# Writing out the tile loops of two expert stages, and moving a copy between two activation passes

**Trace summary.** How to read it: one execution, slowest core, us unless ns; L and a number is a source line. 1 busy time by engine, 2 the same in 40 slices (tenths; PEclk the granted TensorE clock), 3 DMA queues, 4 the chain that set the end, 5 groups by cost and what they waited for, 6 DMA issues and landing times. The chain is left out here.

```text
span 1071.8 us, 23396 instructions
## 1 busy us (share of the span) xinstructions
PE 944.4 (88%) x6116; PEld 830.2 (77%) x6117; DVE 623.5 (58%) x1357; ACT 523.5 (49%) x952; POOL 388.8 (36%) x360
## 2 busy tenths in 40 slices
PE   7899999989499989999898467999669999999994
PEld 6457789989388868888788356999658888898884
DVE  7834556788356656565554366678735555555542
ACT  5233544453066656565564145554336545655631
POOL 3110002166335555445343322246515334324421
PEclk9999999999699999999999789999879999999998
DMA  9900011322846776757555390612446444434221
GB/s 368 363 1 1 20 40 35 113 78 87 270 148 161 232 233 182 203 146 241 139 165 148 94 392 1 217 58 87 126 172 192 117 115 142 107 79 136 40 38 26
DMA packets 82896, 147.70 MB, mean 138 GB/s; under 512 B 7697, under 2 KB 66449, under 8 KB 78737
## 3 DMA queue, kind: packets, MB, share of 16 engines
q1 hardware_dynamic: 57008, 115.42, 30.4%
q0 software_dynamic: 14016, 19.41, 10.2%
q10 hardware_dynamic: 11808, 12.10, 4.0%
HBM read 119.21 MB, written 27.69 MB: 137 GB/s over the span
## 5 line engine op out<-in xcount | busy, mean ns | idle before, releaser
L1765 PE MATMUL PS<-w2hi,hThi 128*128 (+1 forms) x608 | 179.9, 296 | 1.2 <-issue 1.1
L1767 PE MATMUL PS<-w2hi,hTlo 128*128 (+1 forms) x608 | 173.2, 285 | 0.0
L1766 PE MATMUL PS<-w2lo,hThi 128*128 (+1 forms) x608 | 173.2, 285 | 0.0
L1403 DVE TENSOR_TENSOR hrow<-PS,b_bc 128x512 f32<-128x512 f32 x152 | 101.4, 688 | 79.9 <-PE PS L1740 45.2
L1738 PE MATMUL PS<-w1hi,xThi 128*128 (+1 forms) x312 | 132.5, 425 | 13.8 <-DVE xTlo L1376 9.3
L1550 PE MATMUL PS<-Xhi,Uhi 128*128 128x256 f32 x512 | 130.0, 292 | 11.9 <-ACT Uhi L677 7.8
L1059 DVE TENSOR_TENSOR Ulo<-AT,Uhi 128x1024 fp32r<-128x1024 f32 x86 | 105.0, 1227 | 53.6 <-ACT Uhi L677 53.2
L573 POOL TENSOR_TENSOR w2lo<-raw,w2hi 128x1024 f32 (+1 forms) x44 | 108.0, 2517 | 61.8 <-issue 40.2
L1551 PE MATMUL PS<-Xlo,Uhi 128*128 128x256 f32 x512 | 125.1, 282 | 0.0
L1740 PE MATMUL PS<-w1hi,xTlo 128*128 (+1 forms) x312 | 125.0, 401 | 0.0
L1739 PE MATMUL PS<-w1lo,xThi 128*128 (+1 forms) x312 | 124.6, 399 | 0.0
(11 more groups left out here) (203 smaller groups left out, 1809.4 us busy)
## 6 DMA issues: line engine op xcount, KB each, us to landing
raw<-in_L_ffn_W_dram SPq DMA_DIRECT2D x48, 1024.0 KB, 4.9
AT<-in_adj_dram SPq DMA_DIRECT2D x32, 1024.0 KB, 14.8
b_bc<-in_L_ffn_b_dram SPq DMA_DIRECT2D x24, 512.0 KB, 5.6
xg<-xs_d ACTq DMA_DIRECT2D x82, 144.0 KB
R<-in_x_dram SPq DMA_DIRECT2D x8, 512.0 KB, 4.1
xs_d<-dummy SPq DMA_DIRECT2D x26, 144.0 KB, 2.8
b_bc<-in_L_ffn_b_dram SPq DMA_DIRECT2D x24, 128.0 KB, 5.9
out_dram<-R SPq DMA_DIRECT2D x16, 128.0 KB, 1.7
```

Of the source, the lines that this page charges most:

```text
L1403: dve.tensor_tensor(hrow[:, b * BANK:(b + 1) * BANK], PS[:, H_PS[b], :], bias, ALU.add).then_inc(S(f"h_biased{l}"), 1)
L1765: pe.matmul(yp, hThi[:, k, :], hi, start=(k == 0), stop=False)
L1766: pe.matmul(yp, hThi[:, k, :], lo, start=False, stop=False)
L1767: ins = pe.matmul(yp, hTlo[:, k, :], hi, start=False, stop=(k == HC - 1))
```

**Timings so far.**

| what | value |
|---|---|
| median of 3 runs | 1072.4 us (1071.42 to 1079.01) |
| the profiled execution: its time, its span | 1073.51 us, 1071.8 us |
| PE, PEld busy in the span | 944.4 us (88%), 830.2 us (77%) |
| DVE, ACT, POOL busy | 623.5, 523.5, 388.8 us |
| first expert stage, about 290 to 600 us: PE busy in 320:560 | 224.5 of 240 us |
| second expert stage, about 790 to 1060 us: PE busy in 800:1040 | 232.2 of 240 us |
| granted clock in 360:400, 560:600, 960:1000, 1000:1040 | 0.96 each |
| granted clock in the other 40-us stretches of 320:560 and 800:960 | 1.00 |
| DMA share of 320:560, by stretch of 40 us | 0.64, 0.77, 0.68, 0.60, 0.64, 0.61 |
| DMA share of 800:1040 | 0.59, 0.43, 0.44, 0.41, 0.43, 0.23 |
| instruction queues q8 and q14 | 0.51 and 0.26 MB |

**Reference program.**

```python
x = x + gnn0(layernorm(x), adj)          # D^-1/2 A D^-1/2 @ (x @ W), twice
x = x + ffn0(layernorm(x))               # 16 experts, top 2, relu
x = x + gnn1(layernorm(x), adj)
x = x + ffn1(layernorm(x))               # 8 experts, top 2, gelu
# one expert e of ffn0, for the tokens that chose it:
h = relu(x @ W1[e] + b1[e])              # 256 -> 1024
y = h @ W2[e] + b2[e]                    # 1024 -> 256
out = sum over the two chosen e of gate[e] * y
```

**Change tried.** The loop over the sure tiles is written out in Python on PE, ACT, DVE and POOL, with no loop left and the table value of the next tile carried from each tile to the one after (`seen`). The pairs that aren't sure are nested: each pair's branch holds its two tiles and the test of the next pair. And ScalarE's x_hi (with its copy of the side columns) goes between the two activation passes of a tile instead of behind them. The loop of the weight loads on the SP queue stays.

```diff
@@ act, tile
                     for b in range(HB):
+                        if b == HB - 1:
+                            x_hi(t + 1, 1 - odd)
                         act.wait_ge(S(f"h_biased{l}"), HB * t + b + 1)
                         act.activation(hrow[:, b * BANK:(b + 1) * BANK], hrow[:, b * BANK:(b + 1) * BANK],
                                        func, scale=gate_col[:, odd:odd + 1] if l == 0 else 1.0).then_inc(S(f"h_act{l}"), 1)
-                    x_hi(t + 1, 1 - odd)
                     seen = (look(act, l, t + 1), (e, opens)) if ahead else None
@@ pe, experts (act, dve and pool in the same way; pool carries no seen)
-                for n in range(2 * PEEL[l]):
-                    seen = tile(1 + n // 2, n % 2, seen=seen)
-                with pe.Fori(1 + PEEL[l], SURE[l] // 2, 2) as first_pair:
-                    seen = None
-                    for n in range(4):
-                        seen = tile(first_pair + n // 2, n % 2, seen=seen, ahead=n < 3)
-
-                with pe.Fori(0, RUNS[l]) as r:
-                    run_used = pe.value_load(table[0:1, 1, ds(r * (2 * RUN) + SURE[l], 1)], min_val=0, max_val=1)
-                    with pe.If(run_used == 1):
-                        with pe.Fori(0, RUN) as i:
-                            pair = r * RUN + SURE[l] // 2 + i
-                            used = pe.value_load(table[0:1, 1, ds(pair * 2, 1)], min_val=0, max_val=1)
-                            with pe.If(used == 1):
-                                seen = None
-                                for odd in range(2):
-                                    seen = tile(pair, odd, seen=seen, ahead=odd == 0)
-                            pe.nop()
+                for t in range(2, SURE[l]):
+                    seen = tile(t // 2, t % 2, seen=seen, ahead=True)
+
+                def more(pair, seen):
+
+                    if pair == SURE[l] // 2 + RUN * RUNS[l]:
+                        return
+                    used = pe.value_load(table[0:1, 1, 2 * pair:2 * pair + 1], min_val=0, max_val=1)
+                    with pe.If(used == 1):
+                        for odd in range(2):
+                            seen = tile(pair, odd, seen=seen, ahead=True)
+                        more(pair + 1, seen)
                     pe.nop()
 
+                more(SURE[l] // 2, seen)
                 pair = pe.value_load(last[0:1, l:l + 1], min_val=SURE[l] // 2 - 1, max_val=SURE[l] // 2 + RUN * RUNS[l] - 1)
```

More of the change, by code:

```diff
@@ L37, in moe_gnn_kernel @@
     assert all(s % 2 == 0 for s in SURE)
-    PEEL = [(s // 2 - 1) % 2 for s in SURE]
     RUN = 2
@@ L595, in expert_moves, with more @@
                 pool.wait_ge(S("routed"), l + 1)
-                for n in range(2 * PEEL[l]):
-                    tile(1 + n // 2, n % 2)
-                with pool.Fori(1 + PEEL[l], SURE[l] // 2, 2) as first_pair:
-                    for n in range(4):
[L600 to L605, removed]
-                            pair = r * RUN + SURE[l] // 2 + i
-                            used = pool.value_load(table[0:1, 1, ds(pair * 2, 1)], min_val=0, max_val=1)
-                            with pool.If(used == 1):
-                                for odd in range(2):
-                                    tile(pair, odd)
-                            pool.nop()
+                for t in range(2, SURE[l]):
+                    tile(t // 2, t % 2)
+                def more(pair):
+                    if pair == SURE[l] // 2 + RUN * RUNS[l]:
+                        return
+                    used = pool.value_load(table[0:1, 1, 2 * pair:2 * pair + 1], min_val=0, max_val=1)
+                    with pool.If(used == 1):
+                        for odd in range(2):
+                            tile(pair, odd)
+                        more(pair + 1)
                     pool.nop()
+                more(SURE[l] // 2)
                 pair = pool.value_load(last[0:1, l:l + 1], min_val=SURE[l] // 2 - 1, max_val=SURE[l] // 2 + RUN * RUNS[l] - 1)
@@ L970, in experts @@
                 seen = None
-                for n in range(2 * PEEL[l]):
-                    seen = tile(1 + n // 2, n % 2, seen=seen)
-                with act.Fori(1 + PEEL[l], SURE[l] // 2, 2) as first_pair:
-                    seen = None
-                    for n in range(4):
-                        seen = tile(first_pair + n // 2, n % 2, seen=seen, ahead=n < 3)
[L978 to L984, removed]
-                                seen = None
-                                for odd in range(2):
-                                    seen = tile(pair, odd, seen=seen, ahead=odd == 0)
-                            act.nop()
+                for t in range(2, SURE[l]):
+                    seen = tile(t // 2, t % 2, seen=seen, ahead=True)
+                def more(pair, seen):
+                    if pair == SURE[l] // 2 + RUN * RUNS[l]:
+                        return
+                    used = act.value_load(table[0:1, 1, 2 * pair:2 * pair + 1], min_val=0, max_val=1)
+                    with act.If(used == 1):
+                        for odd in range(2):
+                            seen = tile(pair, odd, seen=seen, ahead=True)
+                        more(pair + 1, seen)
                     act.nop()
+                more(SURE[l] // 2, seen)
                 pair = act.value_load(last[0:1, l:l + 1], min_val=SURE[l] // 2 - 1, max_val=SURE[l] // 2 + RUN * RUNS[l] - 1)
@@ L1427, in experts, with more @@
                 seen = None
[L1428 to L1445, removed]
+                for t in range(2, SURE[l]):
+                    seen = tile(t // 2, t % 2, seen=seen, ahead=True)
+                def more(pair, seen):
+                    if pair == SURE[l] // 2 + RUN * RUNS[l]:
+                        return
+                    used = dve.value_load(table[0:1, 1, 2 * pair:2 * pair + 1], min_val=0, max_val=1)
+                    with dve.If(used == 1):
+                        for odd in range(2):
+                            seen = tile(pair, odd, seen=seen, ahead=True)
+                        more(pair + 1, seen)
                     dve.nop()
+                more(SURE[l] // 2, seen)
                 pair = dve.value_load(last[0:1, l:l + 1], min_val=SURE[l] // 2 - 1, max_val=SURE[l] // 2 + RUN * RUNS[l] - 1)
```

**Predicted.** TensorE was taken to set the pace in both expert stages; 11.3 us of issue idle time, 6 us of waits and 5 us of clock, about 22 us in sum, gave 1050 us, between 1038 and 1066.

**Outcome.** Faster: a run takes 3.0% less time than it did.

The changed kernel takes 1043.25 us (median of 4 runs, 1039.74 to 1044.56) against 1074.63 us before (median of 4, 1071.42 to 1079.01): a ratio of 0.970, 95% interval 0.9654 to 0.9747, some 31 us faster. The profiled execution took 1044.56 us, its span is 1042.8 us.

A forecast was written before the change was run, and what follows sets the result against it.

The forecast's parts named there:

- Idle time of TensorE under "issue": Before a tile's first instruction in both expert stages: 14.3 us gone, less about 3 us for remaining jumps.
- That looks like the sequencer fetching code again behind a jump: Where TensorE's tile loops turn: code fetched again, up to 2.03 us at a time, as reason for the 14.3 us.
- Half of the waits for xTlo and the activated rows: TensorE's waits in both expert stages, from ScalarE and VectorE turning the same loops: perhaps 6 of 11.7 us goes.
- The moved x_hi ... I count it as nothing: On ScalarE: shortens the xTlo wait, puts about the same time before the second activation pass; counted as nothing.
- The clock, 5 of 6.4 us: TensorE slower behind a turn's gap: four 40-us stretches at granted clock 0.96, 1.6 us each; 5 us taken back.
- The rival: Straight code fetched late stalls TensorE 1 to 2 us every second tile, about 1100 us; chance 0.06 for slower by over 1%.

**Why the prediction was right, and one term of it was not.**

The prediction was 1050 us, between 1038 and 1066, by a sum of about 22 us; measured were 1043.25 us and 31 us. Direction, place and most of the sum held; one term was wrong, and the mechanism given for another was.

**Main cause, as measured: the control flow of the tile loops, about 25 us.** With loops written out and pairs nested, but x_hi (the copy that makes the high half of the next tile's x on ScalarE) where it was, the kernel took 1050.33 us against 1075.96, 25.6 us less. By the medians half of it, 12.9 us, is in the 12 extra tiles, where branches of a run, an inner loop and a pair follow each other; the other half, 12.7 us (1063.25 us with only the sure tiles written out), is in the sure tiles. In the stages of single traces the same steps are 8.7 and 15.0 us, so the halves are rough. With x_hi moved the control flow is worth 24.3 us (1067.59 to 1043.25), which two steps share: 10.8 us with the loops of ScalarE, VectorE and GpSimd written out and TensorE's kept, 13.6 us with TensorE's written out too. The moved x_hi comes on top with 7 to 8 us; 25.6 and 7.1 make 32.7 us, against the 1075.96 us of the kernel before beside these runs, where the result itself has 31.4.

**Idle time of TensorE under "issue", 14.3 us less 3, taken as TensorE's own: held.** Not all of the 14.3 us stands before a tile's first transpose, as the prediction has it: 12.9 us do, in gaps of up to 2.8 us and not 2.03, 1.1 us stand before the last `down` and 0.3 before an `up`. The sum is right all the same, for in the changed kernel 2.7 us are left, all of them before the last `down` of a stage. With TensorE alone left in its loops the kernel took 1056.81 us, 13.6 us more than changed; in the trace's two stages it is 10.0 us. Forecast were 11.3, and one part of it shows directly: in that run TensorE sat idle under issue before that transpose for 10.4 us in the whole span, in the changed kernel not at all.

**"That looks like the sequencer fetching code again behind a jump": this step failed.** The instruction queue that carries TensorE's code moved 0.51 MB with loops, whether the other engines looped or not, and 0.98 MB written out; a loop that fetched its four tiles at each turn would have moved nearly as much as the straight code. Between 350 and 600 us, where most of the first stage's turns and its eight extra tiles lie, the kernel before moved one block of 16 KB there, the straight one 17. The Trainium skill ("Runtime: NRT & Kernel Launch", Instruction fetch mechanics) says that a taken branch forces a fetch where its target lies outside the current window of two pages, and gives TensorE an instruction memory of 128 KiB. Four tiles of 7.5 KB each, by the queues' bytes here, are 30 KB, which fit into it. The trace agrees, in that a turn fetched nothing. What a turn does cost depends on its neighbour. Before the change five tiles of the second stage with a turn behind them took 6.71 to 6.72 us, the floor, and one, at whose start ScalarE was still splitting weights, took 8.31 us. In the quiet tiles, I take it, the sequencer is far enough ahead of the matmuls to branch and read its table unseen, and in a tile where `up` starts the moment its data comes it has no lead. That reading fits these rows, but no run tested it, and what inside a turn takes the time (branch, table reads, register work) was not taken apart for TensorE.

**Half of the waits for xTlo and the activated rows, 6 us, from ScalarE's and VectorE's loops: right for the waits, too low for the time.** With all loops gone and x_hi last, TensorE's waits for xTlo and for activated rows fell from 14.3 to 9.8 us, by 4.5 us. But the loops of the three other engines were worth 10.8 us (1067.59 against 1056.81 us, both with x_hi moved), with the clock in it. Where the rest lies was not traced to a wait. VectorE sat idle under issue before the bias addition for 31.3 us in the kernel before and 2.8 us after; the forecast priced only the 11.7 us that arrived at TensorE under the other engines' names. Straight code in which the table values were read anew at the old turns cost 7.7 us and gave VectorE half of that idle time back (14.9 us). Straight code with the tile number in a register cost 7.1 us by the medians, 4.0 us in the stages of its trace.

**"The moved x_hi ... I count it as nothing": this term failed, by 7 to 8 us.** Moved alone in the kernel before it gave 8.4 us (1067.59 against 1075.96), and taken back from the changed kernel it cost 7.1 us (1050.33 against 1043.25). The prediction set the time that the move takes off the xTlo chain equal to the time that it puts before the second activation. In a tile of the second stage at whose start ScalarE was still splitting weights (the last such tile) they are not equal: with the move xTlo ended 0.60 us earlier, which is about the length of the activation (0.63 us) no longer in front of x_hi, and the second activation ended 0.31 us later. The later activation showed in full, as 0.30 us more for the eight transposes; the rest, 0.30 us, was the gain of the tile. With x_hi last and all else changed TensorE had finished its transposes and waited for xTlo 17 times, about 0.35 us at 15 of them, 7.1 us in all. From the kernel before to the changed one its wait for xTlo fell from 9.3 us to 1.9, and its wait for activated rows rose only from 5.0 to 6.8. With the loops kept, the latter rose to 11.4 us, and the kernel was 8.4 us faster all the same; 5.2 us of that run's 9.6 us in the stages are busy time, so the waits listed do not tell the whole gain.

**The clock, 5 of 6.4 us: right in kind, its size not settled.** Of the four 40-us stretches at a granted clock of 0.96, 960:1000 went to 1.00 and 360:400 stayed; the other two now hold the ends of the stages and can't be compared. TensorE's busy time fell from 944.4 to 936.2 us with the same 6116 matmuls, and the w2 group's mean from 296 to 293 ns. In the two stages alone it fell by 12.9 us. The mean granted clock of whole runs was 0.952 to 0.958 before and 0.956 to 0.960 after; by its medians, 0.9555 and 0.958, TensorE lost some 48 and 44 us of its full speed, an estimate of 4 us for the clock, no larger than the scatter of single runs. The rest of the 12.9 us is unexplained; waits that lengthen a row, as the 1.34 us of transposes above the usual 1.04, count as busy. The clock is not a part beside the others: every time above holds its share of it, and no run took the two apart.

**The rival, fetches of straight code that come late beside 60 to 77% busy DMA engines, 1100 us: did not happen.** The instruction queues carried twice the bytes (0.77 to 1.56 MB) in nearly the same traffic (147.7 and 148.5 MB), and the straight tiles without a split run at 6.71 us, as in the loop. One gap of this kind is there, at the end of each stage, where TensorE jumps over the unused extra pairs: it is idle for 1.5 and 1.3 us under issue before the last `down`, against 1.1 us and nothing in the kernel before, and from the last x transpose to the last matmul it takes 11.0 us in the second stage, against 9.5 with TensorE looping. A block on q8 starts 0.16 us (at 581.41) and 0.10 us (at 1026.11) before TensorE goes on; at the 1.1 us of the kernel before there is none. In the second stage, q8 between 1026.0 and 1026.3 us, and TensorE:
```profile
q8 instruction: 1, 0.02, 24.5%
```
```profile
1026.21 0.38 PE L1753 MATMUL PS<-w2hi,hThi 128*128 128x256 f32 x1 [1.26 <-issue]
```
That fits a fetch of the jump's target; no run removed the jump. With x_hi last the two gaps were 3.8 us together.

**What to carry to other kernels.**

Here, with TensorE alone in its loops, a turn cost nothing behind quiet tiles and 0.8 us behind a tight one (7.85 against 7.02 us): compare the distance between tiles at turns with quiet and with busy tiles before pricing a turn, and look at every engine's idle time under issue, not only the pace-setter's. Bytes in the instruction queues, and when they move, tell whether a loop is fetched again. Where two chains meet on one in-order engine, do not cancel them against each other unmeasured: moving a short instruction ahead of a long one takes the long one's length off its own chain and puts only the short one's length onto the other, here 0.60 against 0.31 us.

**What the runs showed of the hardware.**

- TensorE's code comes by its own queue, q8: 0.51 MB in all three kernels in which TensorE keeps its loops, 0.98 MB written out, about 7.5 KB for a tile of 36 matmuls and 10 transposes. Loops of four tiles that turned back six times were not fetched again, nor was the loop over the extra pairs: one block of 16 KB in the 250 us from 350 to 600.
- Twice the instruction bytes beside 60 to 80% busy DMA engines left the tile's floor at 6.71 us.
- The clock does not fall at every gap. With TensorE looping a gap of 1.34 us in the second stage left the w2 matmuls at 0.28 us, and the stretch 1000:1040 at a granted clock of 1.00 (2.4 GHz); in the kernel before, a gap of 2.03 us was followed by w2 matmuls of 0.41 us, in a stretch (560:600) at 0.96. With TensorE looping:
```profile
1011.98 0.43 PE L1735 MATMUL PS<-ident,xg 128*128 128x128 f32 x2 [1.34 <-issue]
...
1012.65 0.28 PE L1755 MATMUL PS<-w2lo,hThi 128*128 x1
```
- Reading three table values with nothing carried left VectorE idle under issue for 0.9 us at a time (14.9 us in 16 waits, against 2.8 us in 4 with everything carried).
- A jump over code that was never run went with an idle gap of TensorE of 1.3 to 1.5 us, and a block on q8 started 0.10 to 0.16 us before the gap's end.
